# Rows of tokens scattered to the experts' slots, and expert results scattered to their tokens

### Which function is being tuned?

```python
h = tok(x)                                  # patch embedding, two blocks of attention and gated MLP
h = _layernorm(h + attn(h))                 # third attention, scores -(q - k)^2
# the mixture of experts, on token rows
n = (h - mu) * rsqrt(var + 1e-5) * ln_g + ln_b
topk_vals, topk_idx = top_k(n @ w_r.T + b_r, 2)
gates = softmax(topk_vals)
hid = gelu(n @ W1[e] + b1[e])               # 128 -> 512, for each expert e
expert = hid @ W2[e] + b2[e]                # 512 -> 128
mixed = gates[0] * expert[topk_idx[0]] + gates[1] * expert[topk_idx[1]]
out = _layernorm(h + mixed)
```

### What does the change do?

In the image stage each token's row itself is scattered to its two slots (`slot_x`), with the number of the pair (token and choice) beside it (`slot_pair`): eight indirect transfers per image in place of four. The slots of `slot_x` are filled with zeros first, one piece per image. In the expert stage SyncE loads a block of `slot_x` directly, and GpSimd scatters the block's results to `pair_rows`, by token and choice. In the last stage groups of four tokens are loaded with plain transfers, three groups ahead, and the last scaling moves to ScalarE. Some durations in `plan` are also rewritten, so that the order of the image stage is laid out anew.

```diff
-SENDS = 4
+SENDS = 8
+CLEARS = 4
+GROUP = 4
+SETS = 3
 # plan(): several durations rewritten, among them
-step((i, f"values{a}"), PE, 1480, due + VALUES_LATER, after_values, [(i, f"pv{a}")])
+step((i, f"values{a}"), PE, 1680, due + VALUES_LATER, after_values, [(i, f"pv{a}")])
-step(("duo", n), PE, 240 + 186 * max(passes), due - DUO_EARLY, after)
+step(("duo", n), PE, 550 if max(passes) == 1 else 735, due - DUO_EARLY, after)
 # SyncE, image stage
+def clear_rows(n, first, rows):
+    if n >= CLEARS:
+        sp.wait_ge(rows_cleared[n % CLEARS], n // CLEARS * 16)
+    sp.dma_start(regions[:, first * D:(first + rows) * D].rearrange("e (p n) -> p e n", p=128),
+                 zeros[:, None, 0:rows].to_broadcast([128, EXPERTS, rows])).then_inc(rows_cleared[n % CLEARS], 16)
 # GpSimd, image stage: send
+pool.wait_ge(rows_cleared[i % CLEARS], 16 * (i // CLEARS + 1))
+src, dst = (hmr[s][0:rows, k, :], slot_x) if piece % 2 else (toku[s][0:rows, n:n + 1], slot_pair)
 pool.indirect_dma_start(
-    out=slot_token, out_offset=bass.IndirectOffsetOnAxis(ap=slotu[s][0:rows, piece:piece + 1], axis=0),
-    in_=toku[s][0:rows, k:k + 1], in_offset=None).then_inc(slots_sent[s], 16)
+    out=dst, out_offset=bass.IndirectOffsetOnAxis(ap=slotu[s][0:rows, n:n + 1], axis=0), in_=src, in_offset=None
+).then_inc(slots_sent[s], 16)
 # SyncE, expert stage, one block
-wait_apart(sp, now_ready, numbers_used)
-sp.dma_start(eidx[1 - k][:, :], slot_token[bass.ds(row, BLK), :].rearrange("(p c) o -> p (c o)", p=128)
-             ).then_inc(idx_loaded[1 - k], 16)
+wait_apart(sp, turned, turns)
+load_rows(bass.ds(it * 2 + (k + 4), 1), k)     # exr[k] <- slot_x, 256 KB
 wait_apart(sp, act_done, chunks)
 load(1 - k, e_next, 0, E1, w1_loaded[1 - k])
 wait_apart(sp, y_ready, done)
 load(k, e, E1, E2, w2_loaded[k])
-store(k, it)
+wait_apart(sp, y_stored[k], sent)
+load_numbers(bass.ds(it * 2 + (k + 2), 1), k)
 # GpSimd, expert stage, one block
-wait_apart(pool, now_ready, nth(it, k, 1, 1))
+wait_apart(pool, y_ready, it * 2 + (k + 3))
+wait_apart(pool, idx_loaded[k], it * 16 + 16)
 for c in range(BC):
     pool.indirect_dma_start(
-        out=exr[k][:, c, :], out_offset=None, in_=token_rows,
-        in_offset=bass.IndirectOffsetOnAxis(ap=enow[k][:, c:c + 1], axis=0)).then_inc(gathered[k], 16)
+        out=pair_rows, out_offset=bass.IndirectOffsetOnAxis(ap=eidx[k][:, c:c + 1], axis=0),
+        in_=ey[k][:, c, :], in_offset=None).then_inc(y_stored[k], 16)
 # last stage: loads (SyncE), VectorE and ScalarE of one group
-gather_rows(it, groups)                        # GpSimd, two gathers of 128 rows per token
+sp.dma_start(y_rows[k][first:first + parts, :, 0:n, :], pair_groups[first:first + parts, :, t:t + n, :]
+             ).then_inc(rows_got[k], 16)
+# VectorE, mixes(g): 8 scalar_tensor_tensor, 4 bn_stats, 4 bn_aggr; scales(g - 1): reciprocal, scalar_tensor_tensor
-dve.tensor_scalar(fin[k][0:parts, :], mix[k][0:parts, 1, :], bn2[k][0:parts, 0:1], rs[k][0:parts, :],
-                  ALU.subtract, ALU.mult).then_inc(fin_ready[g], 1)
+act.activation(fin[k][0:halves, j, :], mix[k][0:halves, j, :], ACT.Identity, bias=shift[k][:, j:j + 1],
+               scale=rs[k][:, j:j + 1]).then_inc(fin_ready[k], 1)
```

More of the change, by code:

```diff
@@ L46, in sizes @@
     region = region_blocks * BLK
-    return blocks, region_blocks, region, EXPERTS * region + blocks * BLK
+    return blocks, region_blocks, region, EXPERTS * region + 2 * BLK
 def pack_layout(images):
@@ L60, in pack_layout @@
              ("k2_add", 1), ("k2_low", 1),
-             ("lower", HT), ("iota", EXPERTS), ("first", EXPERTS), ("token", 2 * SLOTS), ("inv", 1),
-             ("fill", region_blocks), ("block", blocks)]
+             ("lower", HT), ("iota", EXPERTS), ("first", EXPERTS), ("token", 4 * SLOTS), ("inv", 1),
+             ("fill", region_blocks), ("block", blocks), ("limit", blocks), ("span", EXPERTS)]
     at, out = 0, {}
@@ L169, in plan @@
                ("mean6", DVE, 160, ["sum6"], (), ["sum6"]), ("root6", POOL, 1000, ["mean6"], (), ()),
[L170 to L177, removed]
+               ("token_rows", ACT_E, 520, ["root6", "rows", sent], (), ()), ("stream_rows", ACT_E, 520, ["token_rows"], (), ["rows"]),
+               ("biased", DVE, 266, ["root6", "logits"], (), ["logits"]), ("top", DVE, 534, ["biased"], (), ()),
+               ("spare", ACT_E, 195, ["top"], (), ()),
+               ("index", DVE, 481, ["top"], (), ()), ("onehot", DVE, 210, ["index"], (), ()),
+               ("slots", PE, 453, ["onehot"], ["slots"], ()), ("count", DVE, 208, ["slots", last], (), ["slots"]),
+               ("place", DVE, 800, ["count"], (), ()), ("number", DVE, 430, ["place"], (), ()),
+               ("weigh", DVE, 544, ["spare", "number"], (), ())]
+              + [(f"send{p}", POOL, 1200, ["number", "stream_rows"] + ([f"send{p - 1}"] if p else []), (), ()) for p in range(SENDS)])
     for n in range(N + 3):
@@ L193, in plan @@
             if p % 2:
-                step(("split", n), DVE, 180, due - TURNED_EARLY, [("max", n), ("max", n - 1)])
+                step(("split", n), DVE, 285, due - TURNED_EARLY, [("max", n), ("max", n - 1)])
                 step(("turned", n), PE, 200, due - TURNED_EARLY, [("split", n)], [("turned", n)])
-                step(("lift", n), DVE, 275, due - LIFT_EARLY, [("turned", n)], (), [("turned", n)])
+                step(("lift", n), DVE, 328, due - LIFT_EARLY, [("turned", n)], (), [("turned", n)])
         if n >= 3:
@@ L276, in vit_moe_kernel @@
     window_of = {(i, a): n for n, (_, i, a) in enumerate(windows)}
[L278 to L281, removed]
+    pairs = 2 * images * HT
+    assert all_slots % 128 == 0
+    stream_rows = nc.dram_tensor("stream_rows", [2 * images, HT, D], F32, kind="Internal").ap()
+    slot_x = nc.dram_tensor("slot_x", [all_slots, D], F32, kind="Internal").ap()
+    slot_pair = nc.dram_tensor("slot_pair", [all_slots, 1], U32, kind="Internal").ap()
+    pair_rows = nc.dram_tensor("pair_rows", [2 * pairs + all_slots, D], F32, kind="Internal").ap()
     with ExitStack() as ctx:
@@ L356, in vit_moe_kernel @@
         slotu = each("slotu", [HT, 4], U32)
-        tokf = each("tokf", [HT, 2])
-        toku = each("toku", [HT, 2], U32)
+        tokf = each("tokf", [HT, 4])
+        toku = each("toku", [HT, 4], U32)
         gates = sb("gates", [HT, tiles, 2])
-        slots = sb("slots", [HT, tiles, 2])
         nxt = sb("nxt", [HT, EXPERTS])
-        zeros = sb("zeros", [128, BC], U32)
+        zeros = sb("zeros", [128, T])
+        no_pair = ptw[1][:, 0:all_slots // 128].bitcast(U32)
         hid = [x[:, 0:EC * BLK].rearrange("p (f n) -> p f n", f=EC) for x in ptw]
@@ L396, in vit_moe_kernel @@
         assert halves <= 128
[L397 to L411, removed]
+        turned_gates = sb("turned_gates", [halves, HT, 2])
+        by_choice = sb("by_choice", [HT, 2, halves])
+        y_rows = [ptw[0][:, k * 2 * GROUP * D:(k + 1) * 2 * GROUP * D].rearrange("p (c t n) -> p c t n", c=2, n=D) for k in range(SETS)]
+        x_rows = [x[:, 0:GROUP * D].rearrange("p (t n) -> p t n", n=D) for x in thw[0:SETS]]
+        mix, fin = ([ptw[1][:, (first + k) * GROUP * D:(first + k + 1) * GROUP * D].rearrange("p (t n) -> p t n", n=D)
+                     for k in range(SETS)] for first in (0, SETS))
+        bn6 = [sb(f"bn6{k}", [halves, GROUP, 6]) for k in range(SETS)]
+        bn2 = [sb(f"bn2{k}", [halves, GROUP, 2]) for k in range(SETS)]
+        sd = [sb(f"sd{k}", [halves, GROUP]) for k in range(SETS)]
+        rs = [sb(f"rs{k}", [halves, GROUP]) for k in range(SETS)]
+        shift = [sb(f"shift{k}", [halves, GROUP]) for k in range(SETS)]
         eps = sb("eps", [128, 1])
@@ L432, in vit_moe_kernel @@
         zeros_ready = sem("zeros_ready")
+        pairs_ready = sem("pairs_ready")
+        rows_cleared = sems("rows_cleared", CLEARS)
+        tail_cleared = sem("tail_cleared")
         table_cleared = sem("table_cleared")
@@ L453, in vit_moe_kernel @@
         top_step = sems("top_step", SLOTS)
-        gd_ready = sems("gd_ready", SLOTS)
-        ge_ready = sems("ge_ready", SLOTS)
-        chosen_ready = sems("chosen_ready", SLOTS)
+        gd_ready = sem("gd_ready")
+        ge_ready = sem("ge_ready")
+        chosen_ready = sem("chosen_ready")
         slot_step = sems("slot_step", SLOTS)
@@ L479, in vit_moe_kernel @@
         y_stored = sems("y_stored")
-        idx_ready = sems("idx_ready")
-        gates_ready = sems("gates_ready")
         choices_ready = sem("choices_ready")
         choices_turned = sem("choices_turned")
[L484 to L491, removed]
+        gates_turned = sem("gates_turned")
+        rows_got = sems("rows_got", SETS)
+        stream_got = sems("stream_got", SETS)
+        mix_step = sems("mix_step", SETS)
+        var_ready = sems("var_ready", SETS)
+        sd_ready = sems("sd_ready", SETS)
+        rs_step = sems("rs_step", SETS)
+        stats_ready = sems("stats_ready", SETS)
+        fin_ready = sems("fin_ready", SETS)
```

(197 more changed lines are left out.)

152 lines of the change are left out of this document (38 added, 114 removed).

### Where does the old version spend its time?

How to read it: one execution, slowest core, us unless ns; L and a number is a source line. 1 busy time by engine, 2 the same in 40 slices (tenths; PEclk the granted TensorE clock), 3 DMA queues, 4 the chain that set the end, 5 groups by cost and what they waited for, 6 DMA issues and landing times.

```text
span 3318.0 us, 83272 instructions
## 1 busy us (share of the span) xinstructions
PE 2793.2 (84%) x30568; PEld 2353.4 (71%) x30568; DVE 2373.1 (72%) x7585; ACT 1706.5 (51%) x3422; POOL 978.3 (29%) x1075
## 2 busy tenths in 40 slices
PE   1489999999999999999999999999998499997000
PEld 0367888888888888888888888888886399996000
DVE  1258888888888888888888888888886444443555
ACT  0145655666556665566565665566664254553221
POOL 0002222222222222222222222222221255553776
PEclk6689999999999999999999999999997599999555
DMA  9800111111111111111111111111100166666333
GB/s 57 39 1 21 21 24 23 27 22 24 22 29 21 21 24 22 29 21 21 24 23 28 21 24 22 25 26 21 24 7 6 28 156 165 163 166 123 102 102 97
DMA packets 156195, 151.30 MB, mean 46 GB/s; under 512 B 67776, under 2 KB 118272, under 8 KB 155744
## 3 DMA queue, kind: packets, MB, share of 16 engines
q1 hardware_dynamic: 119728, 111.98, 20.9%
q0 software_dynamic: 21952, 28.29, 4.1%
q10 hardware_dynamic: 14192, 6.46, 0.7%
HBM read 111.38 MB, written 35.23 MB: 44 GB/s over the span
## 4 chain that ended last, share of the span: by engine, by line
PE 68%; DVE 8%; ACT 8%; issue 5%; POOL 4%; DMA 3%; another core or an unknown queue 3%; POOLq 0%; SPq 0%; DVEq 0%
PE misc L1052 9%; PE misc L1090 8%; PE scoresT L997 8%; PE misc L1217 5%; PE misc L960 5%; PE misc L924 5%; PE misc L939 4%; DVE nm L1342 4%; PE misc L1102 4%; PE misc L1064 3%; PE misc L1037 3%; POOL ptw L730 2%; ACT ptw L795 2%; PE scoresT L1188 2%
## 5 line engine op out<-in xcount | busy, mean ns | idle before, releaser
L1342 DVE TENSOR_REDUCE nm<-scores 99x4 f32<-99x788 f32 x768 | 750.4, 977 | 122.4 <-PE scores L985 113.1
L682 POOL TENSOR_TENSOR rn<-ms,minus_half 99x2 f32<-99x2 f32 (+1 forms) x384 | 308.9, 804 | 1781.5 <-DVE ms L1290 1101.4
L795 ACT ACTIVATE ptw<-scoresT 99x792 f32<-99x792 f32 x768 | 636.0, 828 | 179.8 <-PE scoresT L997 162.6
L997 PE MATMUL scoresT<-q_lo,k_lo 32*99 32x198 f32 x3072 | 343.0, 266 | 5.4 <-DVE nm L1342 3.2
L960 PE MATMUL misc<-hT,wp 128*128 128x198 f32 x1536 | 330.4, 346 | 19.3 <-DVE q_hi L1362 18.1
L985 PE MATMUL scores<-k_lo,q_lo 32*99 32x198 f32 (+1 forms) x3072 | 340.3, 267 | 0.0
L691 POOL DMA_INDIRECT slot_token<-toku,slotu x256 | 253.0, 988 | 282.6 <-DVE toku L1477 224.1
L1090 PE MATMUL misc<-hT,wp 128*115 128x198 f32 x1536 | 313.8, 342 | 1.6 <-DVE hT L1307 1.6
L1052 PE MATMUL misc<-ptw,va 99*32 99x198 f32 (+1 forms) x6144 | 308.6, 341 | 2.4 <-issue 2.3
L997 PE MATMUL scoresT<-q_hi,k_hi 32*99 32x198 f32 x2048 | 269.1, 291 | 47.1 <-ACT va L789 19.1
L960 PEld LDWEIGHTS misc<-hT,wp 128*128 128x128 f32 x1536 | 254.3, 192 | 56.3 <-issue 53.9
(11 more groups left out here) (175 smaller groups left out, 6135.8 us busy)
## 6 DMA issues: line engine op xcount, KB each, us to landing
imgs<-in_img SPq DMA_DIRECT2D x64, 594.0 KB, 6.1
wp<-in_experts SPq DMA_DIRECT2D x58, 320.0 KB, 3.3
wp<-in_experts SPq DMA_DIRECT2D x59, 258.0 KB
slot_rows<-ptw SPq DMA_DIRECT2D x58, 256.0 KB, 3.6
stream_rows<-srows SPq DMA_DIRECT2D x64, 99.0 KB
out_rows<-ptw SPq DMA_DIRECT2D x197, 32.0 KB
ptw<-stream_rows ACTq DMA_DIRECT2D x98, 64.0 KB
slot_token<-toku,slotu POOLq DMA_INDIRECT x256, 3.6
```

Source lines behind the costliest of these rows:

```text
L682: pool.tensor_tensor(rn[s][:, 0:width], ms[s][:, 0:width], minus_half[:, 0:width], ALU.pow).then_inc(rn_ready[s], 1)
L795: act.activation(pt[m % 2][:, 2 * p:2 * p + 2, :, :], both_heads(scoresT_all), ACT.Exp, scale=SCALE).then_inc(exp_done, 1)
L997: mm = pe.matmul(scoresT[e][0:HT, k * TP:(k + 1) * TP], key[s][r:r + HK, g, k * HT:(k + 1) * HT], q[s][r:r + HK, g, :], start=(part == 0), ...
L1342: dve.tensor_reduce(nm[m % WIDE][:, :, p // 2, j:j + 2, HD].rearrange("p k e -> p e k"), both_heads(scores_all)[:, :, :, 0:T], AX.X, ALU.m ...
```

### How long did it take before?

| what | before |
| --- | --- |
| time, median of 3 runs | 3312.61 us (3309.9 to 3314.76) |
| profiled execution: own time, span | 3320.16 us, 3318.0 us |
| busy share of the span: PE, DVE, ACT, POOL | 84%, 72%, 51%, 29% |
| 200 to 2400 us (image stage): PE busy, POOL busy, DMA share | 2136.25 of 2200 us, 506.92 us, 0.13 |
| 2700 to 2980 us (expert stage): PE busy, POOL busy, DMA share, GB/s | 279.74 of 280 us, 161.19 us, 0.62, 165 |
| 3080 to 3318 us (last stage): PE, DVE, POOL busy, DMA share, GB/s | 0, 136.54, 172.95 of 238 us, 0.39, 100 |
| gather of 128 rows in the expert stage (L713) | 232 times, 977 ns each on POOL |

### What did the forecast say?

It took GpSimd's gathers, then VectorE, to bound the last stage, and TensorE the expert stage. Last stage -119, expert stage -30 and +28, border -5, image stage +5: minus 121, so 3192 us, 8 in 10 between 3140 and 3240.

### What happened to the run time?

The kernel now needs 2.4% less time.

The kernel after takes 3235.77 us (median of 4 runs, 3231.96 to 3237.09) against 3313.69 us before: a ratio of 0.9764, with a 95% interval of 0.9747 to 0.9781. Its profiled execution took 3231.96 us, with a span of 3230.1 us. The time lies inside the range that was given, 44 us above the point. What it is made of is another matter.

The account below looks back on a forecast made before the run.

Parts of the forecast that it names:

- The last stage would fall by 119 us, to 140, with VectorE as its bound at 5.0 us per group: Last stage: without gathers VectorE bounds 25 groups at 125 us; with head and tail 140 us in place of 259.
- the 100 to 130 us that were expected of them: Last stage: transfers of 25.6 MB, 155 us at 165 GB/s, expected in 100 to 130 us as DMA engines were 62% busy.
- SyncE's wait for the scatter would cost 28 us, by a loop of 22 us over three blocks: Expert stage: SyncE waits for each scatter's landing; a 22 us loop against three periods of 20.3, plus 0.5 us per block.
- The prediction's own warning: Expert stage: serial scatter wait, 9 us period, plus 125 us; with image stage 20 us longer, about 3315 us; slower 0.04.
- Direct loads would save 30 us at the last, empty blocks: Expert stage: loading token rows straight ends gathers that stalled the last, empty blocks (6.1 and 8.6 us landings): minus 30 us.
- Nothing at the start: Start to the first ranking matmul: the prediction had no term for it, a forecast difference of 0.
- The image stage would lose 5 us to four more sends and the clears: Image stage: four more sends per image, 52 MB of clears and a newly listed order: plus 5 us.
- The border would gain 5 us: Border between image and expert stages: loses an index load and a gather, gains four sends: minus 5 us.

### Why was the prediction right, and where its sum was not?

The measured 3236 us lies between 3140 and 3240 us and on the right side, but the forecast of 3192 us came near by luck, by errors of opposite sign. The main causes of the measured 78 us (88 between the two profiled executions) are four: a start that is 106 us shorter and a last stage that is 149 us shorter, against an expert stage that is 105 us longer and an image stage that is 59 us longer. With the start of before, by these pieces, the kernel after would have taken about 3340 us and been slower than before (an estimate: 3236 and 106).

- *The last stage would fall by 119 us, to 140, with VectorE as its bound at 5.0 us per group.* The mechanism was right, as the gathers that set the pace are gone, and the term was too small: the stage fell by 149 us, and a group takes about 4 us. VectorE's instructions overlap, so the mean durations (0.347 us for a multiply-add, 2.8 for eight) may not be added up: eight in a row take 2.19 us. A group's VectorE work is 3.4 us by busy time (85.4 us over 25 groups), less than the group takes, so VectorE is not the bound alone. The transfers ran at 245 GB/s, which is 104 us for the 25.6 MB, within the 100 to 130 us that were expected of them.
- *SyncE's wait for the scatter would cost 28 us, by a loop of 22 us over three blocks.* The wait was named, and the loop was drawn wrong. It closes over two blocks, 17.8 us, because VectorE, as its chain in the trace shows, splits first-layer weights for the block two ahead before it copies the results at hand: a late weight load holds the copy, and the copy starts the next scatter. SyncE's own steps between the landing and the weight load also took 4.4 us, which the sum had not. With four buffers for the pair numbers, so that SyncE has no scatter to wait for, and nothing else changed but the unrolling of two loops for it, the kernel took 3121.8 us in place of 3235.8 and a block 6.7 us in place of 8.7. So the wait on SyncE is worth 114 us, and the scatter itself, its writes and GpSimd's issues, costs nothing there. That the order on VectorE is what shortens the loop was not tried by itself. The prediction's own warning, a wait that is serial in each block with a period of 9 us and 125 us more, came nearer to the expert stage than its sum did: 8.7 us and 105 us. (With the 20 us for the image stage, the terms of that warning make 3309 us and not 3315.)
- *Direct loads would save 30 us at the last, empty blocks.* They could save about 6. The landings of 6.1 and 8.6 us (14.7 together; how they became 30 was not said) were read from the chain as if TensorE had stood still through them; its own idle time before the transposes of those blocks was 0.3, 2.2, 3.1 and 0.8 us. These are the two longest, in the kernel before, with the idle time in brackets:

```profile
3019.33 0.66 PE L1196 MATMUL scores<-wp,imgs 128*128 128x128 f32 x4 [2.19 <-DMA imgs<-token_rows,enow]
...
3029.46 0.65 PE L1196 MATMUL scores<-wp,imgs 128*128 128x128 f32 x4 [3.13 <-DMA imgs<-token_rows,enow]
```

With four buffers for the pair numbers, and so without SyncE's wait, the whole expert stage was 9 us shorter than before.

- *Nothing at the start.* This was not seen at all, though the profile showed it: DMA engines nine and eight tenths busy in the first two slices for 57 and 39 GB/s, TensorE at one and four tenths, and the list of transfers has a clear of 516 KB that took 126.1 us to land. The kernel before cleared its slot table in pieces of 16 bytes, and GpSimd waited for that clear before its first root, and so TensorE waited 106 us for the root. The change clears its table of pairs in runs of 3.2 KB (13.6 us to land), and GpSimd waits for it only ahead of its first send (ScalarE waits at its start); moving GpSimd's wait was not tried alone. With the clear alone made contiguous the kernel before took 3202.2 us in place of 3309.1. That is more than the whole measured gain, from a line that is no part of what the change is named for: measured against the kernel before with that line, the kernel after is some 30 us slower (3235.8 against 3202.2 us), and with four buffers for the pair numbers 80 us faster (3121.8 us).
- *The image stage would lose 5 us to four more sends and the clears.* It lost 59, and hardly any of it to those. The kernel before with the contiguous clear, in the order that the change lays out, with four sends and no row clears, took 60 us longer in the image stage than in its own order. The change's kernel without its row sends gained 4 us there. So the order is the cause; which of its steps are to blame stays open. TensorE shows short waits for VectorE's row maxima there that the old order had not (27.7 us in 1600 us). With eight sends to place, the rewritten durations are not to be blamed: with the old ones the kernel took 3412.5 us. The rewritten ones with four sends to place were not tried.
- *The border would gain 5 us.* It lost 2.5: the index load and the gather are gone, but the row sends at its end take the gain back. With the row sends left out the border took 26.9 us, in place of 33.7 with them and 31.2 before.

### What carries over to other kernels?

Where a wait is added to an engine that issues transfers for several blocks ahead, walk the loop through every engine's own order, and not only through the data: here VectorE splits weights ahead of copying results, which by the trace closes the loop over two blocks instead of three, and two more small buffers gave back 114 us. A statically laid-out order is a term of its own: here, four more sends per image in the list lengthened the stage by 59 us, or by 247 with the old durations, while leaving out the row sends and keeping the order gave back 4, so the busy time of what was added did not price it. And look at the first slices of a page: DMA engines nine tenths busy beside 57 GB/s were here a transfer in pieces of 16 bytes, for which GpSimd and behind it TensorE waited 106 us.

### What did the runs show of the hardware?

516 KB written in pieces of 16 bytes took 126.1 us to land, and from 20 to 100 us the DMA engines were busy throughout and moved 5 GB/s; the same bytes in runs of 4 KB took 14.7 us, and the count of packets under 512 bytes fell from 67,776 to 34,752. The Trainium skill (DMA: Bandwidth & Descriptors, Specifications) puts the smallest transfer that runs at line rate at 512 bytes; the trace agrees in direction, and shows how far below it pieces of 16 bytes fall: 5 GB/s here, against 245 in the last stage of the kernel after.

The four scatters of a block took GpSimd 5.2 us from the start of the first issue to the end of the last, and the last of them landed 2.7 us after its issue had ended; none of this shows in the time once SyncE does not wait for it. TensorE's granted clock was 0.97 in the expert stage where each block had a gap, and 1.00 where it had none. At 2838 us, after 0.65 us of work between idle times of 0.96 and 1.36 us, it fell to 0.50, the lower of the two levels (1.2 and 2.4 GHz), until about 2841 us: hidden-layer matmuls took 0.63 us there in place of 0.39. In the block before, an idle time of 1.32 us was not followed by such a fall.
